# A low-rank layer feeding a recurrence: the last output rows summed in PSUM, and rows 64 to 127 of x turned 128 at a time

## The diff under test

The last pair is written in two parts. Its first 24 rows of each batch row are summed on VectorE in step 25, turned on TensorE in steps 27 and 28, copied by ScalarE and written by four writes. The last eight rows are summed in PSUM: in steps 25 and 26 a product of x2T with the identity starts two 32 x 128 blocks, and after the last tanh a product of the states (gathered in `h_last`) with the identity is added to each; VectorE and ScalarE copy one block each, and one write of 32 rows follows. In the load of x, rows 64 to 127 go two to a partition, so that four transposes of 128 x 128 do what eight of 64 x 128 did, and ScalarE puts even and odd rows in place. Two products of step 0 (`bias_start(0, 1, 1)` and `first_input_product(1, 1, 0)`) now stand ahead of the last `keep_busy` before the recurrence. The definitions of the new tiles and semaphores are left out.

```diff
@@ -133,6 +135,8 @@
         l_ring = sb("l_ring", [P, K2, 2, W], BF16)
         y_sb = sb("y_sb", [P, K2, B, PAIR])
         o_sb = sb("o_sb", [P, D])
+        h_last = sb("h_last", [P, K2, LAST * B])
+        o_last = sb("o_last", [B * LAST, D])
         h_hi = h_ring[:].bitcast(BF16).rearrange("p k s (b w) -> p k s b w", w=2)[:, :, :, :, 1]
         h_start_hi = h_start[:].bitcast(BF16).rearrange("p k (b w) -> p k b w", w=2)[:, :, :, 1]
         r_hi = r_ring[:].bitcast(BF16).rearrange("p k s (b w) -> p k s b w", w=2)[:, :, :, :, 1]
@@ -209,6 +213,9 @@
         y_ready = sem("y_ready")
         yT_ready = sem("yT_ready")
         o_ready = sem("o_ready")
+        packed = sem("packed")
+        last_psum = sem("last_psum")
+        last_ready = sem("last_ready")
         out_done = sem("out_done")
         block = ctx.enter_context(nc.Block())
@@ -286,6 +293,17 @@
         def more_rows_out(h):
             return free_bank(0, h)[:, 2 * P:4 * P]
+        EARLY = PAIR - LAST
+        EARLY_SUMS, X2_LAST, EARLY_TURN, EARLY_ROWS = TS - LAST + 1, 9, 11, 12
+        def early_rows():
+            return bank[0][:, D:2 * D]
+        def last_rows(k):
+            return bank[1 + k][0:B * LAST, 0:P]
         def over_pairs(body):
             for pair in range(NPAIR):
@@ -314,7 +332,9 @@
             load_w2(B1)
             sp.dma_start(wx_sb[:], Wx.rearrange("(k p) n -> p k n", p=P)).then_inc(ld_wx, 16)
             load_w2(A1)
-            sp.dma_start(x_sb[T0:P, :, 0], x[:, T0:P].rearrange("b p d -> p b d")).then_inc(ld_x_more, 16)
+            sp.dma_start(xb_sb[:].rearrange("p r d -> p (r d)"),
+                         x[:, T0:P].rearrange("b (q r) d -> b q (r d)", r=2)).then_inc(ld_xb, 16)
             for n in range(1, NTT):
                 load_x(n)
@@ -328,10 +348,16 @@
                 if not first:
                     write_pair(pair - 1)
                 if last:
-                    write_pair(pair)
+                    sp.wait_ge(o_ready, pair + 1)
+                    for b in range(B):
+                        sp.dma_start(out[b, PAIR * pair:PAIR * pair + EARLY, :], o_sb[PAIR * b:PAIR * b + EARLY]).then_inc(
+                            out_done, 16)
+                    sp.wait_ge(last_ready, K2)
+                    sp.dma_start(out[:, PAIR * pair + EARLY:PAIR * (pair + 1), :].rearrange("b t d -> t b d"),
+                                 o_last[:]).then_inc(out_done, 16)
             over_pairs(output)
-            sp.wait_ge(out_done, 16 * NPAIR)
+            sp.wait_ge(out_done, 16 * (NPAIR + B))
         @block.gpsimd
         def _(pool):
@@ -437,6 +463,11 @@
                     act.wait_ge(out_done, 16 * done_pair)
                 nc.scalar.copy(o_sb[:], zbank(1, 0, 0)[:, D:2 * D]).then_inc(o_ready, 1)
+            def move_early_rows(done_pair):
+                act.wait_ge(yT_ready, K2 * (done_pair + 1))
+                act.wait_ge(out_done, 16 * done_pair)
+                nc.scalar.copy(o_sb[:], early_rows()).then_inc(o_ready, 1)
             def fill_mid(tile, m):
                 act.wait_ge(fmid_psum, K2 * (block_of(tile) - 2) + m + 1)
                 nc.scalar.activation(mid[:, m].rearrange("p b t -> p (b t)"), fill_out(tile, 1 + m), ACT.Gelu).then_inc(
@@ -444,8 +475,8 @@
             def fill_more_rows(h):
                 act.wait_ge(rows_psum, h + 1)
-                nc.scalar.copy(xT[:, :, 2 * h:2 * h + 2, T0:P],
-                               more_rows_out(h).rearrange("p (k b t) -> p k b t", k=K2, b=2)).then_inc(rows_moved, 1)
+                nc.scalar.copy(xT[:, :, :, T0:P].rearrange("p k b (q r) -> p r k b q", r=2)[:, h],
+                               more_rows_out(h).rearrange("p (k b q) -> p k b q", k=K2, b=B)).then_inc(rows_moved, 1)
             def fill_rows(tile):
                 n, b = unit_of(tile)
@@ -459,7 +490,8 @@
                     for m in range(K2):
                         act.wait_ge(z_ready, 2 * PAIR * pair + 2 * s + m + 1)
                         zt = zbank(s // TS, s % 2, m)[:, B * (s % TS // 2):B * (s % TS // 2 + 1)]
-                        nc.scalar.activation(h_ring[:, m, slot(pair, s), 0:B], zt, ACT.Tanh).then_inc(h_ready, 1)
+                        state = h_last[:, m, B * (LAST - 1):] if last and s == PAIR - 1 else h_ring[:, m, slot(pair, s), 0:B]
+                        nc.scalar.activation(state, zt, ACT.Tanh).then_inc(h_ready, 1)
                     if not (last and s >= TS):
                         if i == 0:
@@ -480,8 +512,11 @@
                         fill_mid(tile, i - 7)
                     if tile < NUNIT and i == TURN_ROWS:
                         fill_rows(tile)
+                    if last and s == TS + EARLY_ROWS:
+                        move_early_rows(pair)
                 if last:
-                    move_rows(pair)
+                    act.wait_ge(last_psum, 2)
+                    nc.scalar.copy(o_last[:, P:2 * P], last_rows(1)).then_inc(last_ready, 1)
             over_pairs(states)
@@ -585,14 +620,15 @@
                 dve.wait_ge(xp2_ready, tile_no)
                 nc.vector.tensor_tensor(xp[2][:], x_res[:], xp[1][:], ALU.subtract).then_inc(xp3_ready, 1)
-            def output_sum(p, col0, in_pair):
+            def output_sum(p, col0, in_pair, steps=TS):
                 if p == 0 and not (isinstance(in_pair, int) and in_pair == 0):
                     dve.wait_ge(yT_ready, K2 * in_pair)
                 for k in range(K2):
                     last = nc.vector.tensor_tensor(
-                        y_sb[:, k, :, TS * p:TS * (p + 1)],
-                        x2T[:, k, bass.ds(col0, TC)].rearrange("p (t b) -> p b t", b=B),
-                        h_ring[:, k, slot(in_pair, TS * p):slot(in_pair, TS * p) + TS, 0:B].rearrange("p t b -> p b t"), ALU.add)
+                        y_sb[:, k, :, TS * p:TS * p + steps],
+                        x2T[:, k, bass.ds(col0, steps * B)].rearrange("p (t b) -> p b t", b=B),
+                        h_ring[:, k, slot(in_pair, TS * p):slot(in_pair, TS * p) + steps, 0:B].rearrange("p t b -> p b t"),
+                        ALU.add)
                 last.then_inc(y_ready, 1)
             def fill_factor(tile):
@@ -633,9 +669,14 @@
                         fill_factor(tile)
                     if i in (9, 10) and tile % 2 == 0 and block_of(tile):
                         fill_x2(tile, i - 9)
+                    if last and s == TS + EARLY_SUMS:
+                        output_sum(1, (PAIR * pair + TS) * B, pair, TS - LAST)
                 if last:
-                    dve.wait_ge(h_ready, 2 * PAIR * (pair + 1) + 2)
-                    output_sum(1, (PAIR * pair + TS) * B, pair)
+                    first_slot = slot(pair, EARLY)
+                    nc.vector.tensor_copy(h_last[:, :, 0:B * (LAST - 1)].rearrange("p k (t b) -> p k t b", b=B),
+                                          h_ring[:, :, first_slot:first_slot + LAST - 1, 0:B]).then_inc(packed, 1)
+                    dve.wait_ge(last_psum, 1)
+                    nc.vector.tensor_copy(o_last[:, 0:P], last_rows(0)).then_inc(last_ready, 1)
             over_pairs(residues)
@@ -810,6 +851,24 @@
                 nc.tensor.transpose(zbank(1, 0, 0)[:, D + P * n:D + P * (n + 1)],
                                     y_sb[:, n].rearrange("p b t -> p (b t)"), ident[:]).then_inc(yT_ready, 1)
+            def early_transpose(done_pair, n):
+                if n == 0:
+                    pe.wait_ge(y_ready, 2 * done_pair + 2)
+                    pe.wait_ge(o_ready, done_pair)
+                nc.tensor.transpose(early_rows()[:, P * n:P * (n + 1)], y_sb[:, n].rearrange("p b t -> p (b t)"),
+                                    ident[:]).then_inc(yT_ready, 1)
+            def x2_last_rows(k):
+                nc.tensor.matmul(last_rows(k), x2T[:, k, (T - LAST) * B:T * B], ident[:], start=True, stop=False,
+                                 skip_group_check=True)
+            def state_last_rows(k):
+                if k == 0:
+                    pe.wait_ge(packed, 1)
+                pe.wait_ge(h_ready, 2 * PAIR * NPAIR + k + 1)
+                nc.tensor.matmul(last_rows(k), h_last[:, k], ident[:], start=False, stop=True,
+                                 skip_group_check=True).then_inc(last_psum, 1)
             def fill_product(tile, what, c, k):
                 blk = block_of(tile)
                 t0 = BL * blk
@@ -852,13 +911,11 @@
             def turn_more_rows(h):
                 if h == 0:
-                    pe.wait_ge(ld_x_more, 16)
+                    pe.wait_ge(ld_xb, 16)
                     pe.wait_ge(x2_next, 2)
                 for k in range(K2):
-                    for b in range(2):
-                        e = 2 * k + b
-                        last = nc.tensor.transpose(more_rows_out(h)[:, T0 * e:T0 * (e + 1)],
-                                                   x_sb[T0:P, 2 * h + b, 0, P * k:P * (k + 1)], ident[T0:P, T0:P])
```

(22 more changed lines are left out.)

## What the kernel has to compute

```python
# layer 0; factors a1, b1, a2, b2 (rank 8) from the condition of each batch row
u = einsum('btd,bdr->btr', x, a2)
mid = gelu(einsum('btd,dl->btl', x, base_down) + einsum('btr,blr->btl', u, b2))
v = einsum('blr,btl->btr', b1, mid)
out = einsum('btl,kl->btk', mid, base_up) + einsum('bkr,btr->btk', a1, v)
x2 = x + (x + out)
# layer 1
xW = einsum('ntd,dh->nth', x2, Wx) + b
h_t = tanh(xW_t + h_{t-1} @ Wh)        # 512 steps, h_{-1} = cond
result = x2 + h
```

## Baseline

| what | us |
|---|---|
| median of 3 runs (526.53 to 528.35) | 528.21 |
| profiled execution, its own time | 527.65 |
| its span | 525.9 |
| TensorE busy, matmul (96% of the span) | 505.6 |
| VectorE busy (55%) | 291.8 |
| ScalarE busy (33%) | 175.2 |
| TensorE share of the chain that ended last | 94% |
| last output write issued, from the span's start | 522.21 |

### One profiled run, no edit

The page is one execution under the profiler, slowest core; times in us unless marked ns, Lnnn a source line. Parts: engine busy times, 40 slices in busy tenths (PEclk is TensorE's granted clock), DMA queues, the critical chain, the costliest instruction groups (busy, mean ns, idle before and its releaser), DMA issues.

```text
span 525.9 us, 33134 instructions
## 1 busy us (share of the span) xinstructions
PE 505.6 (96%) x14756; PEld 471.9 (90%) x14756; DVE 291.8 (55%) x2272; ACT 175.2 (33%) x1158; POOL 22.2 (4%) x35
## 2 busy tenths in 40 slices
PE   9999999999999999999999999999999999998885
PEld 6569999999999999999999999999999999998884
DVE  2535565565556556555655555555655655565553
ACT  3103333333333333333333333333333333333322
POOL 7350000000000000000000000000000000000000
PEclk9999999999999999999999999999999999999999
DMA  8970000000000000000000000000000000000000
GB/s 292 401 213 4 4 14 4 4 14 4 14 5 14 6 7 11 4 14 4 15 4 14 4 6 14 4 14 4 14 4 5 14 4 15 4 14 3 14 6 11
DMA packets 8114, 16.05 MB, mean 31 GB/s; under 512 B 500, under 2 KB 5924, under 8 KB 7972
## 3 DMA queue, kind: packets, MB, share of 16 engines
q1 hardware_dynamic: 7904, 13.90, 7.8%
q10 hardware_dynamic: 68, 0.05, 0.0%
HBM read 11.85 MB, written 2.10 MB: 27 GB/s over the span
## 4 chain that ended last, share of the span: by engine, by line
PE 94%; ACT 3%; issue 1%; DVE 1%; DVEq 0%; POOL 0%; POOLq 0%
PE bank L881 64%; PE bank L801 7%; PE bank L845 4%; PE bank L826 3%; ACT h_ring L462 3%; PE bank L850 2%; PE bank L840 2%; PE bank L821 2%; PE bank L831 2%; PE bank L648 2%; PE bank L682 2%; PE bank L810 1%; PE bank L661 1%; PE bank L785 1%; PE bank L869 1%
## 5 line engine op out<-in xcount | busy, mean ns | idle before, releaser
L881 PE MATMUL bank<-h_ring,whp 128*128 128x52 bf16 x6132 | 243.3, 186 | 13.2 <-ACT h_ring L462 13.2
L544 DVE TENSOR_TENSOR r_ring<-h_ring 128x4 f32<-128x4 f32 x1022 | 136.6, 164 | 205.7 <-ACT h_ring L462 203.2
L462 ACT ACTIVATE h_ring<-bank 128x4 f32<-128x4 f32 x1024 | 142.1, 174 | 320.3 <-PE bank L881 312.5
L881 PE MATMUL bank<-r_ring,whp 128*128 128x52 bf16 x4096 | 220.5, 185 | 0.0
L881 PEld LDWEIGHTS bank<-h_ring,whp 128*128 128x128 bf16 x6132 | 187.9, 96 | 34.2 <-ACT h_ring L462 25.8
L881 PEld LDWEIGHTS bank<-r_ring,whp 128*128 128x128 bf16 x4096 | 174.6, 96 | 0.0
L881 PE MATMUL bank<-l_ring,whp 128*128 128x52 bf16 (+1 forms) x2048 | 157.4, 178 | 0.0
L548 DVE TENSOR_TENSOR l_ring<-r_ring 128x4 bf16<-128x4 f32 x1024 | 136.2, 162 | 0.0
L881 PEld LDWEIGHTS bank<-l_ring,whp 128*128 128x128 bf16 x2048 | 122.5, 96 | 0.0
L801 PE MATMUL bank<-xp,wxp 128*128 128x32 bf16 x1488 | 63.0, 176 | 0.0
L801 PEld LDWEIGHTS bank<-xp,wxp 128*128 128x128 bf16 x1488 | 50.5, 96 | 0.0
(11 more groups left out here) (123 smaller groups left out, 240.4 us busy)
## 6 DMA issues: line engine op xcount, KB each, us to landing
w_sb<-in_L_cond_W SPq DMA_DIRECT2D x16, 512.0 KB, 11.5
out<-o_sb SPq DMA_DIRECT2D x16, 128.0 KB
x_sb<-in_x SPq DMA_DIRECT2D x3, 512.0 KB, 15.2
x_sb<-in_x SPq DMA_DIRECT2D x2, 256.0 KB, 9.6
w_sb<-in_L_cond_W SPq DMA_DIRECT2D x1, 256.0 KB, 3.6
down_sb<-in_L_cond_base_down SPq DMA_DIRECT2D x1, 256.0 KB, 5.0
wh_sb<-in_L_cond_Wh SPq DMA_DIRECT2D x1, 256.0 KB, 11.1
up_sb<-in_L_cond_base_up SPq DMA_DIRECT2D x1, 256.0 KB, 11.3
```

The lines of the kernel that those rows point to most:

```text
L462: nc.scalar.activation(h_ring[:, m, slot(pair, s), 0:B], zt, ACT.Tanh).then_inc(h_ready, 1)
L544: nc.vector.tensor_tensor(r_ring[:, k, q, 0:B], state_before(pair, s, k)[:, 0:B], state_hi_before(pair, s, k)[:, 0:B], ALU.subtract).then_ ...
L881: return nc.tensor.matmul(zbank(p, q, m)[:, col0:col0 + n], whp[part][:, k, P * m:P * (m + 1)], rhs[:, 0:n], start=False, stop=stop, skip_ ...
```

## Forecast, written ahead of the run

TensorE and its handshake were taken to bound the kernel, a chain over 512 time steps. Terms 0.75 + 0.3 + 0.25 + 0.15 = 1.45 us off 528.21 gave 526.7 us, range 525.3 to 528.2.

## Measured

About level: a run takes 0.46% less time than it did.

The changed kernel takes 524.86 us, the median of six runs (524.09 to 525.19); the kernel before, over six runs, 527.54 us (526.53 to 528.35). The ratio is 0.9954, with a 95% interval from 0.9943 to 0.9964: faster by 0.46%, or 2.68 us between the medians. The profiled execution took 524.89 us, its span is 523.1 us.

A forecast was written before the change was run, and what follows sets the result against it.

The forecast's parts named there:

- I estimate 0.3 us off that: Kernel end: 3.7 us from last write's issue to span end would shrink by 0.3 us, with 32 rows replacing 128.
- The write issued 0.75 us earlier: After the last tanh: one product per half (about 0.3 us) and a half-width copy (about 0.3) issue the write 0.75 us earlier.
- Nothing counted for the early work in the last steps: Last steps: early sums, turning, copy and four writes fall where engines wait, so they were counted as nothing.
- Turning steps, 0.25 us: Tile 0: four 0.39 us transposes replace a full 0.28 us turning in two steps, returning about 0.12 us each, 0.25 in all.
- Step 0, 0.15 us: Step 0: two products leave the chain, saving about 0.3 us; half hidden before the x2T wait, so 0.15 us net.
- The slowdown named as possible, 529.0 us: Last steps: early work delays their tanh and the last write queues behind four others, 1 us lost each way, giving 529.0 us.
- The base: Whole kernel: the time before the change, taken as 528.21 us, from which the predicted gains were subtracted.

## Looking back

### Why the prediction missed the time

- **Main cause.** The new ending makes up most of the gain: alone it took 525.59 us beside 527.17 us, and most of that lies behind the engines' last instruction, where 3.69 us from the issue of the last write to the end of the span became 2.34 us. The old write of 128 rows, with the batch of 4 outermost, went over only 4 of the 16 DMA engines, 32 rows on each, and its packets lasted 1.75 us; the new one puts 4 rows on each of 8 engines, and its packets lasted 0.24 us. The time from the issue instruction's end to the first packet (0.64 us) and from the last packet to the end of the span (0.73 us) stayed the same, and the issue instruction itself grew from 0.53 to 0.72 us. Shown by runs: the kernel before with nothing changed but a last write of 32 rows took 525.90 us, and 2.3 us from issue to end; with all 128 rows still written in one write, but in the order time, batch, which spreads them over 16 engines, 526.12 us and 2.5 us; with 128 pieces of 256 B on 4 engines as before, 525.97 us and 2.4 us.
- **The step that failed: "I estimate 0.3 us off that" for the smaller write.** The term measured 1.35 us, 1.05 us more. The prediction gives no working for the 0.3 us and does not say how many DMA engines the write uses. The DMA records of the kernel before already show its packets at 0.2 to 0.3 of the 16 engines for 1.7 us. The Trainium skill, DMA: Bandwidth & Descriptors, the section on why a DMA increments its semaphore by 16, states that a DMA issued from SyncE is split over the largest number of engines, at most 16, that divides the outermost size of both sides. By that rule the sizes 4, 8 and 32 here give 4, 8 and 16 engines, and the traces agree, with 4, 8 and 16 small packets.
- **The write issued 0.75 us earlier: too much, it was 0.49 us.** From the start of the last tanh to the issue 1.73 us became 1.24 us. The sums left the path and the copy went from 0.37 to 0.26 us, as argued, but the two identity products run one after the other on TensorE and take 0.60 us, where 0.3 us was set for both and the old turning took 0.44 us. Each float32 product stands in the trace as two matmul instructions, each turning as one.
- **Nothing counted for the early work in the last steps: nearly right.** The early sums, turnings and copy left the steps they fall into at 0.94 us, and the four early writes cost nothing that shows (without them the kernel took 525.31 us, no less than the 524.86 us with them). The two x2T products with the identity, which the sum did not name, lengthened their steps from 0.94 to 1.03 and 1.02 us, 0.17 us together.
- **Turning steps, 0.25 us: right, 0.28 us.** Two steps of 1.08 us became 0.94 us each.
- **Step 0, 0.15 us: the mechanism was right, the size too small, 0.25 us.** Two products moved ahead of the recurrence. From the first tanh to the second 1.71 us became 1.46 us, and the half that was taken to stay visible ahead of step 0 is hidden too: 1.20 and 1.19 us from the a1 product to the first tanh. With this and the turning of x alone the kernel took 526.61 us beside 527.17 us.
- **The slowdown named as possible, 529.0 us, did not come.** The last write is not held up by the four others: it lands 2.3 us after its issue with them and without them. The only longer steps are the two with the x2T products.
- **The terms as measured** sum to 1.35 + 0.49 + 0.28 + 0.25 - 0.17 = 2.20 us. The base was also high: 528.21 us was the median of three runs, six gave 527.54 us. 527.54 - 2.20 = 525.34 us against 524.86 us measured; the remaining 0.5 us is within what runs of one kernel differ (1.1 us over six of the changed kernel, 1.8 us over six of the kernel before), and is not accounted for. From 527.17 us, the median of 21 other runs of the kernel before, the same terms give 524.97 us. The profiled pair differ by a further 0.64 us in 12 dummy products at the start, which took 2.06 us before and 1.42 us after. The runs speak against an effect of the change: the kernel with only the write shortened had 1.42 us, and the changed kernel without its early writes 2.46 us.

### What to carry to other kernels

A program that waits for its last write ends only when that write has landed, so look at the DMA records behind its issue: if they show a low share of the engines for a long stretch, the outermost size of the transfer is the lever. Here reordering the rows alone gained 1.05 us, where the whole new ending gained 1.58 us. An output computed in several pieces should leave as late work only what depends on the last step, but the products that replace a sum have to be priced one after the other on their engine, and by the number of instructions that the trace lists for each. A difference in the first microseconds of two traces should be looked up in the traces of other variants before it is put down to the change.

### What was not expected of the hardware

- A write of 128 KB in 128 rows took 1.75 us of packet time on each of 4 engines, and 0.39 us on each of 16, with the same bytes and rows. A piece of 256 B took 18 ns (2.35 us over 132 packets), a row of 1 KB about 53 ns on 4 engines (6.99 us over the same count), with the median record of a row at 46 ns and the longest at 201 ns.
- From the end of the last write's issue instruction to its first packet it was 0.64 or 0.65 us, and from its last packet to the end of the span 0.72 to 0.74 us, in all eight kernels, with 32 KB or 128 KB and on 4, 8 or 16 engines.
- Twelve dummy products near the start took 1.42, 1.46, 1.52, 1.64, 2.06 and 2.46 us in different kernels whose work up to there is the same. Each is a single execution. The granted clock reads 1.00 (the level of 2.4 GHz) in that stretch in the kernels where they took 1.42, 2.06 and 2.46 us, but the single products do not run alike: 421 ns long and 0.213 us apart at first, then 273 ns long and 0.109 us apart, 1.95 times as fast, which is near the ratio of the clock's two levels (1.2 and 2.4 GHz). The change of pace came after 0, 1, 2, 3, 7 or 11 of the twelve, in the order of the six times. That the slow ones ran at 1.2 GHz is a reading of this ratio. The Trainium skill, TensorE: Matmul & The Clock Gate, Part 1, states that the number of products which run at the lower clock at a kernel's start varies from run to run. The durations agree, with 16 to 27 slow dummy products over the eight kernels; no row of the granted clock here shows it.
